# A graph layer over 64 batches: 24 in place of 16 batches multiplied by the weight in stage 1 and kept in DRAM, and the sum over batches split evenly between two engines

### What is the reference?

```
h   = relu(layernorm(x))                  # x: 64 batches x 128 features x 1024 nodes, fp32
avg = mean of h over the batches          # per node a vector of 128
n   = avg / |avg|
sim = (n @ n.T + 1) / 2                   # 1024 x 1024
adj = (sim + g0 > 1 - sim + g1)           # g: gumbel noise, 1024 x 1024 x 2
sym = adj or adj.T;  nmask = sym or identity
common = nmask @ nmask.T;  W = adj * where(sym and common > 1, common^2 / max(common), 0)
Wn  = D^-1/2 W D^-1/2                     # D: column sums of W
out = x + Wn.T (h_b^T weight) + bias      # for each of the 64 batches
```

### What was edited?

- `SPILLED` has twelve pairs: 0, 1, 3, 5, 7, 9, 12, 14, 17, 19, 22, 25. Six quads (2 to 7) are now loaded, and nine take the second way, with 36 batches in place of 44.
- The first eight products lie at places 16 to 23, which the gumbel slots cover (`HOMES`); the others at 0 to 15. SP stores those eight first, then each gumbel load waits for the stores of the products below it. Stores 4 to 7 are put between these loads, and 8 to 11 follow all loads.
- ScalarE makes the first 22 copies, in another order; VectorE makes the last two, before the last pair's chain. The std of the early groups stands behind the relu of the group's last pair; VectorE's small steps in a group come two statistics steps earlier.
- GpSimd adds all 32 even batches, TensorE the 32 odd ones (`BOTH` is empty).
- The weight is loaded after pair 1 instead of pair 2.
- Into quad 0: VectorE scales the first four rows of the first half straight from PSUM; ScalarE copies that half after these have been read, behind two more chunks (`LATER`); node 8 is computed earlier. VectorE finishes tile 1 of quad 0 and adds two pieces before `finish_kept`. GpSimd's first finish waits for all block sums of quad 0 instead of the matrix sums alone.

```diff
-    SPILLED = [1, 3, *range(5, PAIRS - 3, 4)]
-    AHEAD = [0, 2]
+    SPILLED = [0, 1, 3, 5, 7, 9, 12, 14, 17, 19, 22, 25]
+    AHEAD = [2, 4]
+    HOMES = [*range(16, 24), *range(16)]
-    FIRST_CHUNKS = (BEFORE,) * 2 + (AFTER,) * 4 + ((1, 3),) * 6
+    FIRST_CHUNKS = (BEFORE,) * 2 + (AFTER,) * 2 + (LATER,) * 2 + ((1, 3),) * 6
...
+        def spill_below(i):
+            return max(g for g in range(KEPT // 2) if HOMES[2 * g] <= i <= HOMES[2 * g] + 1)
+        LAST_SPILLS = sorted({spill_below(i) for i in range(C, 2 * C)})
...
-            for i in range(0, GSLOTS, 2):
+            for k in range(C, C + KC):
+                spill_group(spill_below(2 * k))
+            for i in range(GSLOTS):
+                sp.wait_ge(s_spill[spill_below(2 * C + 2 * min(i + 1, KC - 1))], 16)
                 load_gumbel(i)
-                load_gumbel(i + 1)
-                spill_group(i)
-                spill_group(i + 1)
+                if i % 2:
+                    spill_group(spill_below(2 * i - 2))
+                    spill_group(spill_below(2 * i))
...
-            for p in range(PAIRS - 1):
+            for p in range(PAIRS):
...
-            pool.wait_ge(s_inner, 7)
+            pool.wait_ge(s_comb, 28)
...
-                    if p == pairs[0] and t != 1 and t + 1 < len(GROUPS):
+                    if p == pairs[-1 if t < 3 else 0] and t + 1 < len(GROUPS):
                         std(t + 1)
-                        if p - 2 in SPILLED[2:]:
-                            keep(p - 2, 0)
-                        if p - 4 in SPILLED[2:]:
-                            keep(p - 4, 1)
...
+                    if p - 3 in SPILLED[:-1]:
                         keep(p - 3, 1)
+                    if p - 2 in SPILLED[:-1]:
+                        keep(p - 2, 0)
...
                     aggregate(t)
+                    for b in range(2):
+                        n = KEPT - 2 + b
+                        dve.wait_ge(s_hw, n + 1)
+                        dve.tensor_copy(kept[:, HOMES[n], :], bank(2 + 2 * b, 2)).then_inc(s_kept_last, 1)
                     whole_chain(t)
...
-            dve.wait_ge(s_repc, 1)
+            dve.wait_ge(s_rep, 3)
             for i in range(KC):
-                scaled(i, 0)
-            for g in range(GSLOTS, KEPT // 2):
+                scaled(i, 0, ps[:, 1, :])
+            for g in LAST_SPILLS:
                 dve.wait_ge(s_spill[g], 16)
...
+                if quad == 0:
+                    finish(quad, 1)
+                    add_kept(quad, 6, u_keep, s_ukeep, s_g21, range(2))
                 finish_kept(quad, 1, v_keep, s_g22, 16 * quad + (0 if quad + 1 < QUADS else 8))
-                finish(quad, 1)
+                if quad:
+                    finish(quad, 1)
                 if quad + 1 < QUADS:
-                    add_kept(quad, 6, u_keep, s_ukeep, s_g21)
+                    add_kept(quad, 6, u_keep, s_ukeep, s_g21, range(4) if quad else range(2, 4))
...
-            pe.wait_ge(s_kept, KEPT)
+            pe.wait_ge(s_kept_last, 1)
             late_times_weight(0, 2)
```

More of the change, by code:

```diff
@@ L272, in gnn_kernel, with evens, odds @@
         block = ctx.enter_context(nc.Block())
+        def evens(p):
+            return p + 1 + sum(q <= p for q in BOTH)
+        def odds(p):
+            return p + 1 - sum(q <= p for q in BOTH)
         def wait(eng, s, value):
@@ L501, in keep @@
                 act.wait_ge(s_hw, n + 1)
-                act.activation(kept[:, n, :], bank(2 + 2 * b, 2), ACT.Copy).then_inc(s_kept, 1)
+                act.activation(kept[:, HOMES[n], :], bank(2 + 2 * b, 2), ACT.Copy).then_inc(s_kept, 1)
             std(0)
@@ L598, in _ @@
             weigh(0, BEFORE)
-            for f in range(2):
-                act.wait_ge(s_rep, 3 + f)
-                act.activation(columns[:, half(f)], ps[:, 1 + f, :], ACT.Copy).then_inc(s_repc, 1)
+            act.wait_ge(s_rep, 4)
+            act.activation(columns[:, half(1)], ps[:, 2, :], ACT.Copy).then_inc(s_repc, 1)
             weigh(0, AFTER)
+            act.wait_ge(s_scaled, KC)
+            act.activation(columns[:, half(0)], ps[:, 1, :], ACT.Copy).then_inc(s_repc, 1)
+            weigh(0, LATER)
             def copy_y(quad, b):
@@ L927, in inner_of @@
                 dve.tensor_tensor(t4, b[1, 0], t2, ALU.subtract).then_inc(s_inner, 1)
-            dve.wait_ge(s_repc, 1)
+            dve.wait_ge(s_rep, 3)
             for i in range(KC):
-                scaled(i, 0)
-            for g in range(GSLOTS, KEPT // 2):
+                scaled(i, 0, ps[:, 1, :])
+            for g in LAST_SPILLS:
                 dve.wait_ge(s_spill[g], 16)
             inner_of(0)
+            dve.wait_ge(s_repc, 2)
             for i in range(KC, C):
-                scaled(i, 0)
+                scaled(i, 0, columns[:, half(0)])
             inner_of(1)
-            dve.wait_ge(s_repc, 2)
             for i in range(C):
-                scaled(i, 1)
+                scaled(i, 1, columns[:, half(1)])
             start = made[0]
@@ L986, in finish, with add_kept @@
                 dve.tensor_tensor(low, twice(seven), low, ALU.add).then_inc(s_fin, 1)
-            def add_kept(quad, slot, to, copied, s):
-                for b in range(4):
+            def add_kept(quad, slot, to, copied, s, banks=range(4)):
+                for b in banks:
                     at = to[:, HALF * b:HALF * b + (QUARTER if b == 3 else HALF)]
```

70 lines of the change are left out of this document (34 added, 36 removed).

### Where does the old version spend its time?

One profiled execution on the slowest core, in us unless ns is written; L12 is line 12 of the kernel. 1 busy time (PEld: TensorE's weight loads), 2 busy tenths in 40 slices (PEclk: granted clock), 3 DMA queues, 4 the chain that ended last, 5 costly groups with the idle time before them and its releaser, 6 DMA issues.

```text
span 948.2 us, 12421 instructions
## 1 busy us (share of the span) xinstructions
PE 909.9 (96%) x4603; PEld 770.4 (81%) x4607; DVE 725.0 (76%) x1492; ACT 352.1 (37%) x565; POOL 215.2 (23%) x178
## 2 busy tenths in 40 slices
PE   3899999798999999999999999999999999999997
PEld 2655565787888888888888988888889888888886
DVE  7899568999978879786858676758586766767687
ACT  4799818542212121223233423342424342424130
POOL 3588533102211111130201111111111111111111
PEclk9899999999999999999999999999999999999999
DMA  9999981321706244361524333241524242424022
GB/s 361 350 347 376 389 316 59 156 89 45 260 25 249 86 181 141 125 199 67 176 91 149 118 115 153 94 173 67 192 76 178 89 178 89 178 76 169 34 101 89
DMA packets 37485, 151.88 MB, mean 160 GB/s; under 512 B 3376, under 2 KB 3504, under 8 KB 34224
## 3 DMA queue, kind: packets, MB, share of 16 engines
q1 hardware_dynamic: 37424, 151.07, 43.3%
HBM read 108.07 MB, written 42.99 MB: 159 GB/s over the span
## 4 chain that ended last, share of the span: by engine, by line
PE 82%; DVE 9%; ACT 6%; issue 2%; DMA 0%; DVEq 0%; ACTq 0%
PE ps L1311 67%; PE ps L1246 7%; ACT main L495 4%; DVE bmem L915 3%; DVE stats L712 2%; PE ps L1089 2%; PE ps L1167 2%; PE ps L1148 1%; ACT bmem L502 1%; DVE bmem L908 1%; PE ps L1108 1%; PE ps L1224 1%; DVE main L1026 0%; DVE bmem L927 0%; ACT half_std L484 0%
## 5 line engine op out<-in xcount | busy, mean ns | idle before, releaser
L1311 PE MATMUL ps<-bmem,main 128*128 128x256 f32 x3136 | 690.4, 379 | 7.4 <-DVE main L993 3.8
L1311 PEld LDWEIGHTS ps<-bmem,main 128*128 128x128 f32 x3136 | 589.7, 190 | 85.2 <-issue 5.5
L463 POOL TENSOR_TENSOR main<-main 128x256 f32<-128x256 f32 x32 | 27.5, 859 | 533.0 <-ACT main L621 477.2
L993 DVE TENSOR_TENSOR main<-ps,main 128x512 f32<-128x512 f32 x124 | 76.5, 623 | 82.4 <-PE ps L1311 82.4
L593 ACT ACTIVATE main<-ps 128x512 f32<-128x512 f32 x88 | 52.3, 597 | 199.9 <-PE ps L1246 199.9
L1002 DVE TENSOR_TENSOR main<-main 128x256 f32<-128x256 f32 (+1 forms) x256 | 119.4, 539 | 0.0
L453 POOL TENSOR_TENSOR main<-main 128x256 f32<-128x256 f32 (+1 forms) x96 | 92.1, 985 | 118.9 <-DVE main L986 118.9
L1246 PEld LDWEIGHTS ps<-w_sb,main 128*128 128x128 f32 x704 | 91.2, 191 | 4.8 <-ACT main L537 0.6
L1246 PE MATMUL ps<-w_sb,main 128*128 128x128 f32 x704 | 91.8, 275 | 0.5 <-issue 0.5
L833 DVE TENSOR_TENSOR main<-main 128x256 f32<-128x256 f32 x112 | 47.0, 420 | 53.8 <-PE ps L1311 50.6
L712 DVE BATCH_NORM_STATS2 stats<-main 128x6 f32<-128x512 f32 x128 | 81.0, 672 | 4.6 <-DMA main<-in_x 4.6
(11 more groups left out here) (98 smaller groups left out, 534.9 us busy)
## 6 DMA issues: line engine op xcount, KB each, us to landing
main<-in_x SPq DMA_DIRECT2D x108, 512.0 KB, 5.6
main<-in_x SPq DMA_DIRECT2D x32, 1024.0 KB, 7.0
out<-main SPq DMA_DIRECT2D x31, 1024.0 KB, 4.9
main<-spill SPq DMA_DIRECT2D x9, 1024.0 KB, 6.9
bmem<-in_L_gnn_gumbel SPq DMA_DIRECT2D x8, 1024.0 KB, 8.9
spill<-bmem SPq DMA_DIRECT2D x8, 1024.0 KB, 13.5
spill<-main SPq DMA_DIRECT2D x2, 512.0 KB, 2.9
out<-main SPq DMA_DIRECT2D x1, 512.0 KB, 4.9
```

The lines of the kernel that those rows point to most:

```text
L993: dve.tensor_tensor(at, piece(slot, b), at, ALU.add).then_inc(s, 1)
L1311: last = pe.matmul(piece(slot, b)[:, QUARTER * e:QUARTER * (e + 1)], left_[:, blk(c)], right_[:, c, :], start=slot in FRESH and b < 3 and ...
```

### What were the times without the change?

| | us |
|---|---|
| median of three runs | 948.14 (946.9 to 948.69) |
| profiled execution | 950.07 |
| its span | 948.2 |
| TensorE busy | 909.9 (96%) |
| VectorE busy | 725.0 (76%) |
| ScalarE busy | 352.1 (37%) |
| GpSimd busy | 215.2 (23%) |

### What did the forecast say?

TensorE, busy 96%, was taken as the main bound, with ScalarE in stage 1 and VectorE sharing from 179.5 to 239.3 us. Terms -14.2 + 0.6 - 1.7 + 0.5 - 2.2 = -17.0 us gave 931 us, range 926 to 939.

### Faster or slower?

The kernel now needs 1.4% less time.

The changed kernel takes 935.02 us, the median of four runs (933.45 to 936.86), the old one 948.28 us beside it: a ratio of 0.9863 (95% interval 0.9843 to 0.9884), 13.3 us less. Forecast were 931 us, 926 to 939, and faster with a chance of 0.95. The time lies in the range, 4 us above the forecast. Of the four runs the fastest had a mean granted clock of TensorE of 0.997 and the other three, 934.93 to 936.86, one of 0.994.

What follows compares the result with a forecast made beforehand.

Steps and rivals of the forecast that it cites:

- The last stage: Last stage, TensorE: eight fewer batches remove 16 chunks of 0.89 us from the bound engine, minus 14.2 us.
- Stage 1, ScalarE: Stage 1: six more product copies on ScalarE, partly hidden in early gaps by the later standard deviation, plus 0.6 us.
- The end of the sum: End of stage 1: TensorE adds one batch of the last pair instead of two, minus 1.7 us.
- The transfers: Hand-over from stage 1: four more megabytes stored, gumbel loads wait for stores, mostly covered; plus 0.5 us, bounds 0 and 9.9.
- a sign that it is wrong: Whole kernel: VectorE waiting over 2 us for a DMA was named as showing the prediction wrong.
- The rule on the shared port: First threshold: two-input VectorE and SBUF-reading GpSimd instructions exclude each other; by it the term about 1, kept at 0.5 us.
- Quad 0: Start of stage 3: VectorE's additions end sooner, so TensorE waits less; net minus 2.2 us, bounds -4 and +2.
- The direct reading: Quad 0: VectorE scales its first half straight from PSUM without ScalarE's copy; its inner sums start 0.6 us earlier.
- The stores exposed whole: Gumbel tiles come 9.9 us later and VectorE or GpSimd waits; 9.4 over the term, 940.5 us, chance 0.13.
- Serial latency: First threshold: waiting stores and loads do not overlap, everything behind it 25 us late, 956 us, chance 0.02.
- ScalarE in full: Stage 1: ScalarE pays all six copies, VectorE holds its period; 7 instead of 0.6 us, 937.5 us, chance 0.13.
- freed quads waiting: Last stage: TensorE in quads freed of chunks waits for VectorE, a few microseconds per quad, 940 us, chance 0.03.

Runs made afterwards that it cites:

- the two runs on the split: GpSimd adds 31 even batches, TensorE both of the last pair: on the changed kernel 934.81 us; on it with stores 0 to 3 among the x loads 933.2 us.
- the kernel with early stores: Changed kernel with stores 0 to 3 issued among the x loads, after those of pairs 16, 19, 22 and 25, instead of after all: 931.44 us.
- early standard deviation: Changed kernel with the standard deviation of pairs 5 and 6 requested ahead of the relu of pair 4, as before: 940.04 us.
- old finish: Changed kernel with quad 0's end as before: tile 1's finish and all four additions behind finish_kept, GpSimd behind the matrix sums: 937.1 us.
- late threshold: Changed kernel with the third threshold, which waits for gumbel 2, moved behind the scaling of the mean vectors: 934.82 us.
- old hand-over: Changed kernel with stage 3's start as before: both scale columns copied ahead of four chunk copies, VectorE scaling from the copy: 934.99 us.
- both edits: Changed kernel with stores 0 to 3 among the x loads and one relu of reloaded x behind the scale-column copy and two chunk copies: 931.33 us.

### Why was the prediction right, and where it was off?

**The last stage** (14.2): measured 14.1, and again 7.1 for eight chunks. The reason it rested on, an unbroken run of TensorE in quads without chunks, is shown: 254.09 us.

**Stage 1, ScalarE** (+0.6): measured +0.1. From pair 9's relu to the last one ScalarE took 67.0 us where the steps gave 66.8, and pair 9's relu came 0.4 us sooner than forecast. The mechanism is shown by its removal: the order of the standard deviation moves the last relu by 2.9 us in the old kernel and 4.9 in the new. That eight more keeps cost nearly nothing is true only in the sum with it; the last four cost 0.68 us each. A part of what the gap cost went through TensorE's lower clock, which the prediction hadn't priced for ScalarE. TensorE's 7.0 us per dense group was held within the h1 slots, as said, but with less room than the text let one think.

**The end of the sum** (-1.7): the column sums came 1.2 us sooner, 1.3 without the 0.1 of stage 1, 0.2 of it lost to ScalarE's squares; the two runs on the split show 1.8 without the late transfers, and with them nothing that can be told from the spread.

**The transfers** (+0.5) are the term that was mis-sized: 1.7. I had put store 4's landing at 112 and the threshold at 113.5; it came at 115.19. Stores 0 to 3 went out between 91.6 and 95.3, and the queues carried 229 GB/s from 92 to 94 us and 287 from 94 to 96 where I had them full at 426. By an estimate from these figures that is 0.7 MB less moved, 1.6 us of the 3.2; the rest stays open. Gumbel 2 was due at 117.5 and held VectorE to 120.15, being issued only at 107.43 behind a store's landing. The prediction named a VectorE wait of over 2 us for a DMA as a sign that it is wrong, and there was one of 6.16 us. But its own figures held such a wait: VectorE ended its steps at 109.0 and was to get store 4 at 112 to 113.5. The sign was set badly, and the 1.7 us are the better measure. The comparisons weren't quite back to back either (0.73 us).

The rule on the shared port that I weighed there did not come to bear: the threshold ran at 115.19, when GpSimd's last addition was over, in 1.23 us. It did in the kernel with early stores: the first threshold ran from 108.56 in 1.24 us, and the GpSimd addition that began beside it at 108.77 took 3.24 us, where the additions of the changed kernel take 2.4; the last three took 8.22 us instead of 7.36, with VectorE's sums waiting for them. SBUF — State Buffer, section Who interferes with whom, in the Trainium skill, says that a VectorE instruction with two SBUF inputs contends with a GpSimd instruction that reads SBUF. The trace agrees, at a price of 0.9 us.

**Quad 0** (-2.2): measured -1.3. The direct reading gave 0.7 (0.6 forecast) and the new end of quad 0 2.0, together 2.7 where 2.2 were forecast. The wait of 0.88 us that took the place of the 1.38 was right. What the prediction left out is VectorE's wait for the second scale copy, 1.44 us, behind the same relu for which it charged TensorE alone. So 1.4 us of loss stood where it had nothing, and VectorE's four additions ended at 230.4 instead of 228.6. That TensorE showed no wait for them was in part luck: its slow first products made it late too (about 230.6 by the estimate of 108 instructions from 207.25, forecast 229.1). In the five profiles with the new end of quad 0 where they ran fast, TensorE waited 1.14 or 1.15 us there. In rows, 0.42 in place of 0.95 at 227.06 is the gain on GpSimd's side, and 1.48 in place of 0.95 us for one sum at 230.66 the price of moving it.

**The sum.** -14.1 + 0.1 - 1.3 + 1.7 - 1.3 = -14.9 us between the profiled executions (15.0 between the spans), where -17.0 was forecast: 1.2 us short at the transfers, 0.9 in quad 0, 0.4 at the end of the sum, 0.1 in the last stage, and 0.5 to the good in stage 1.

**From the profile to the median.** I subtracted the 1.9 us by which the old kernel's profiled execution lay above its median. The new one's lies at its median (934.93 and 935.02), so about half of the 3.9 us between 931.1 and 935.0 is this conversion, and the other half the terms above. The old kernel's excess did not carry over. Its executions differ by some 3 us, as do the new one's, and the two profiled ones needn't be alike; which term above holds the 1.9 us that the medians lack isn't known.

**The rivals.** The stores exposed whole (+9.4) were wrong in size, but right in kind: with them early the similarities start 2.5 us sooner. Serial latency (a load issued only after a store has landed) is in the chain, 14.03 and 12.62 us long, but the queues were busy meanwhile (425 GB/s from 96 to 102 us, 405 from 100 to 110), and the delay was 1.7 us and not 25. ScalarE in full and freed quads waiting did not happen.

### What carries over to other kernels?

Work that leaves the bound engine in a stage without gaps can be priced by one duration times a count, and it held to 1%; everything lost was lost at the two hand-overs between stages. When transfers are added there, look first at whether the queues have room earlier: here four megabytes of stores fitted under loads that the compute paced, with the last relu no later. Where several limits lie within a microsecond or two, removing one may show nothing, so test such edits together. And before you explain a difference of 1 to 2 us between two profiles by the edit, look whether the same instructions outside it took the same time in both: here 16 products that took 2.05 or 3.6 us, whatever the edit, had moved VectorE's next steps by 1.5 us. The distance from one engine's step to the next hand-over, compared over all profiles, tells what sets a stage.

### What did the runs show of the hardware?

TensorE's clock moved times of 1 to 2 us between runs of like programs, in three places.

- The late product behind the column sums took 2.03 us or, at the lower level, up to 3.49. The lower clock showed in five of the six profiles in which TensorE had waited 0.2 to 0.8 us ahead of the column sums (with twelve and ten pairs, early standard deviation, old finish, late threshold; not with the old hand-over, 0.38 us), and in none of the seven without such a wait.
- The first 16 degree products came behind a wait of 1.41 us in all thirteen profiles. They took 3.39 to 3.68 us in five (before, changed, both edits, old end of quad 0, early stores with the old split) and 2.05 in eight.
- The first products of quad 0 took 14.01 us after 3.84, 3.72, 4.22, 2.21, 2.18, 2.17 and 2.07 us of idle time, and 12.32 after 3.62, 2.23, 2.17, 2.03, 1.62 and 1.61.

What decides it stays open; nothing was run on it alone.
